# One fused attention and mixture-of-experts kernel: the FFN weights are turned and split one fill a step inside attention, and the weights part goes

## What was changed

The weights block is gone. The weights are cut into 49 fills of one PSUM bank: 41 of them are made in attention and 8 at the start of the route block.

- In attention, from step 8 on, SyncE loads one fill a step into one of two `raw` buffers; TensorE turns it (four transposes) into the next bank of `ring`, so that five turns share the two banks instead of four; VectorE writes the high part and then the low part. The fills are the down projections of 8 experts, the shared down projection (4), the shared gate/up (6), the experts' gate/up (22) and the router (1).
- The down projections of the other 8 experts are turned at the start of route, ahead of and between its first transposes, through four banks; ScalarE writes the high part, VectorE the low part.
- The spare rows of `token_rows` (32 writes of 128 KB) are written in steps 1 to 4 of attention.
- The order within a step is new on all four engines. On TensorE unit 5's turn and on GpSimd `normalize` of units 3 to 5 move into the next step, on ScalarE the copy of unit 2 too, and on VectorE `low_probs` is two instructions, the first of them a step earlier.
- To make room, `p_t`, `o_hi` and `o_lo` have one buffer each, `x_in`, `x_res` stand in for `xn`, `x_sum`, the staging of the attention weights lies in the FFN's weight tiles, and the constants of route are filled in route. VectorE's loop over the sequences is written out, GpSimd's and ScalarE's in part.

The diff, cut to its core (the new orders on ScalarE and GpSimd left out):

```diff
-        pt1 = sb("pt1", [P, KVS, TT, G, P], fp32)
-        o_hi, o_lo = sb("o_hi", [P, STEPS, G, SEQ], fp16), sb("o_lo", [P, STEPS, G, SEQ], fp16)
+        words = KVS * TT * G * P
+        pt1, spent = spare[:, 0:words].rearrange("p (j t g n) -> p j t g n", j=KVS, t=TT, g=G), spare[:, words:].bitcast(fp16)
+        halves = KVS * 2 * G * P
+        p_t = spent[:, 0:halves].rearrange("p (j s g n) -> p j s g n", j=KVS, s=2, g=G)
+        o_hi, o_lo = [spent[:, halves + i * G * SEQ:halves + (i + 1) * G * SEQ].rearrange("p (g n) -> p g n", g=G)
+                      for i in range(2)]
+        DEEP = 2
+        raw = sb("raw", [P, DEEP, 2 * D], fp32)
...
-                sp.wait_ge(s_p_lo, per_step(b, p, 1, 1))
-                if not before_step(b, p, 2):
-                    sp.wait_ge(s_heads, per_step(b, p - 2, TT, 1))
-                sp.dma_start_transpose(p_t[:, p % 2].rearrange("p j s g n -> p (j s g) n"),
+                sp.wait_ge(s_p_lo, per_step(b, p, KVS, KVS))
+                if not before_step(b, p, 1):
+                    sp.wait_ge(s_heads, per_step(b, p - 1, TT, 1))
+                sp.dma_start_transpose(p_t.rearrange("p j s g n -> p (j s g) n"),
                                        p_parts[:].rearrange("p j s g n -> p (j s g n)")).then_inc(s_p_t, 16)
...
+            def clear_spare(part):
+                if part == 0:
+                    sp.wait_ge(s_raw_clear, 1)
+                n = len(spare_rows) // STEPS
+                for rows in spare_rows[part * n:(part + 1) * n if part < STEPS - 1 else None]:
+                    sp.dma_start(rows, raw[:, 0, 0:D].bitcast(fp16)).then_inc(s_spare, 16)
+            def load_weights(k):
+                if k == 0:
+                    sp.wait_ge(s_spare, 16 * len(spare_rows))
+                if k >= DEEP:
+                    sp.wait_ge(s_raw_t, k - DEEP + 1)
+                for where, source in units[k].loads(raw[:, k % DEEP]):
+                    sp.dma_start(where, source).then_inc(s_raw[k % DEEP], 16)
             def sequence(b):
@@ -208,6 +263,8 @@
                     if is_step(b, p + 1):
                         turn_heads(b, p + 1, 0)
                     turn_probs(b, p)
+                    if 1 <= b * STEPS + p <= STEPS:
+                        clear_spare(b * STEPS + p - 1)
                     if is_step(b, p + 1):
                         turn_heads(b, p + 1, 1)
                     if p == 1:
@@ -217,8 +274,10 @@
                             store(b - 1)
                     if p == 2 and b + 2 < n_seq:
                         load_next(b + 1)
-                    if p == 3 and b + 1 < n_seq:
-                        load_residual(b + 1)
+                    if fill_of(b, p + AHEAD) is not None:
+                        load_weights(fill_of(b, p + AHEAD))
+                    if p == 0 and b:
+                        load_residual(b)
...
+            def split_weights(b, p):
+                k = fill_of(b, p)
+                if k is None:
+                    return
+                dve.wait_ge(s_raw_t, k + 1)
+                for bank, high, low in units[k].parts(ring[turn_slot[b * STEPS + p, None]]):
+                    ins = dve.tensor_scalar(high, bank, W_SCALE, None, ALU.mult)
+                ins.then_inc(s_raw_hi, 1)
+                dve.wait_ge(s_raw_hi, k + 1)
+                for bank, high, low in units[k].parts(ring[turn_slot[b * STEPS + p, None]]):
+                    ins = dve.scalar_tensor_tensor(low, bank, W_SCALE, high, ALU.mult, ALU.subtract)
+                ins.then_inc(s_raw_lo, 1)
...
-            def step(b, p, after, norm, later):
+            def step(b, p, after, norm, later, weights=False):
                 back, zero, one, two = is_step(b, p - 1), is_step(b, p), is_step(b, p + 1), is_step(b, p + 2)
-                if back:
-                    heads_lo(b, p - 1, 1)
                 if zero:
-                    low_probs(b, p)
-                    maxima(b, p, 5)
-                    recips(b, p, 3)
+                    low_probs(b, p, 1)
                 if two:
                     multiply(b, p + 2, 0)
                 if one:
                     maxima(b, p + 1, 0)
+                if zero:
+                    recips(b, p, 3)
+                if weights:
+                    split_weights(b, p - 1)
+                if one:
                     maxima(b, p + 1, 1)
                 if zero:
                     recips(b, p, 4)
+                    recips(b, p, 5)
+                if one:
+                    recips(b, p + 1, 0)
                 if later and p == 3:
                     norm_moments(b + 2)
                 if back:
                     add_heads(b, p - 1)
-                if zero:
-                    recips(b, p, 5)
+                if two:
+                    multiply(b, p + 2, 1)
                 if after and p == 2:
                     result_stats(b - 1)
                 if norm and p == 1:
                     low_xn(b + 1)
                 if one:
-                    recips(b, p + 1, 0)
-                if two:
-                    multiply(b, p + 2, 1)
-                if one:
                     maxima(b, p + 1, 2)
                     recips(b, p + 1, 1)
                 if zero:
                     heads_lo(b, p, 0)
+                if norm and p == 0:
+                    norm_apply(b + 1)
                 if one:
                     maxima(b, p + 1, 3)
                     maxima(b, p + 1, 4)
-                if norm and p == 0:
-                    norm_apply(b + 1)
                 if after and p == 2:
                     result_moments(b - 1)
+                if one:
+                    low_probs(b, p + 1, 0)
+                    maxima(b, p + 1, 5)
+                if zero:
+                    heads_lo(b, p, 1)
                 if one:
                     recips(b, p + 1, 2)
...
+            def wait_slot(b, p, u):
+                before = turn_before[b * STEPS + p, u]
+                if before is not None and before[1] is None:
+                    pe.wait_ge(s_raw_lo, fill_of(0, before[0]) + 1)
+                elif before is not None:
+                    pe.wait_ge(s_free, copied_by(0, *before))
+            def turn_weights(b, p):
+                k = fill_of(b, p)
+                if k is None:
+                    return
+                pe.wait_ge(s_raw[k % DEEP], 16 * (k // DEEP) + 16 * len(units[k].loads(raw[:, k % DEEP])))
+                wait_slot(b, p, None)
+                for out_, in_, rows in units[k].turns(ring[turn_slot[b * STEPS + p, None]], raw[:, k % DEEP]):
+                    last = pe.transpose(out_, in_, ident32[0:rows, 0:rows])
+                last.then_inc(s_raw_t, 1)
             def prob_transposes(b, p, u):
                 j, t, h0, heads, keys = unit[u]
                 pe.wait_ge(s_norm, per_step(b, p, UNITS, u + 1))
-                if u >= 4:
-                    pe.wait_ge(s_free, copied_by(b, p, u - 2))
-                elif not before_step(b, p, 1):
-                    pe.wait_ge(s_free, copied_by(b, p - 1, u + 2))
+                wait_slot(b, p, u)
                 for i in range(4):
                     kb, h = divmod(i, heads)
-                    last = pe.transpose(ring[u % 2][:, i * P:(i + 1) * P],
+                    last = pe.transpose(ring[turn_slot[b * STEPS + p, u]][:, i * P:(i + 1) * P],
                                         probs[:, u, h * keys + kb * P:h * keys + (kb + 1) * P], ident32[:])
                 last.then_inc(s_full, 1)
...
-            def step(b, p, parity):
+            def step(b, p, parity, weights=True):
                 back, zero, one, two = is_step(b, p - 1), is_step(b, p), is_step(b, p + 1), is_step(b, p + 2)
                 if zero:
                     score(b, p, 3)
+                if back:
+                    prob_transposes(b, p - 1, 5)
+                if zero:
                     score(b, p, 4)
+                if weights:
+                    turn_weights(b, p - 1)
                 if back:
                     heads_second(b, p - 1)
+                if zero:
+                    score(b, p, 5)
                 if two:
                     project(b, p + 2, 0, parity)
-                if zero:
-                    score(b, p, 5)
+                if one:
+                    score(b, p + 1, 0)
                 if back:
                     out_projection(b, p - 1, 0)
                 if one:
-                    score(b, p + 1, 0)
+                    score(b, p + 1, 1)
+                if back:
+                    out_projection(b, p - 1, 1)
                 if zero:
                     prob_transposes(b, p, 2)
-                if one:
-                    score(b, p + 1, 1)
-                if zero:
-                    prob_transposes(b, p, 3)
-                if back:
-                    out_projection(b, p - 1, 1)
                 if two:
                     project(b, p + 2, 1, parity)
                 if zero:
-                    prob_transposes(b, p, 4)
```

(180 more changed lines are left out.)

364 lines of the change are left out of this document (122 added, 242 removed).

## What the kernel has to compute

```python
def attn(x, Wq, Wkv, Wo):                       # 32 query heads, 8 key/value heads, 64 wide
    q, k, v = split_heads(x @ Wq, x @ Wkv)
    q, k = rope(q), rope(k)
    scores = where(causal, -inf, q @ k.T * 64 ** -0.5)
    return (softmax(scores) @ v) @ Wo
def ffn(x, gate_w, expert_gate_up, expert_down, shared_gate_up, shared_down, shared_gate_vec):
    # 16 experts of width 176, top 4 of them for each row; shared expert of width 704
    combine = top4_normalised(softmax(x @ gate_w.T))
    shared = silu_mul(x @ shared_gate_up.T) @ shared_down.T * sigmoid(x @ shared_gate_vec.T)
    for w_gu, w_d, cw in experts:
        acc += (silu_mul(x @ w_gu.T) @ w_d.T) * cw[:, None]
    return shared + acc
x = x + attn(layernorm(x), Wq, Wkv, Wo)
x = x + ffn(layernorm(x), gate_w, expert_gate_up, expert_down, shared_gate_up, shared_down, shared_gate_vec)
```

## Baseline

| | before |
|---|---|
| time, median of 3 runs | 1730.32 us (1728.27 to 1730.38) |
| profiled execution: its time | 1729.36 us |
| profiled execution: its span | 1727.6 us |
| PE busy | 1562.9 us, 90% |
| ACT busy | 1311.9 us, 76% |
| DVE busy | 1164.1 us, 67% |
| POOL busy | 1144.0 us, 66% |
| mean granted clock | 0.949 |

### Profiler output for the unedited kernel

How to read it: one execution, slowest core, us unless ns; L and a number is a source line. 1 busy time by engine, 2 the same in 40 slices (tenths; PEclk the granted TensorE clock), 3 DMA queues, 4 the chain that set the end, 5 groups by cost and what they waited for, 6 DMA issues and landing times. The chain is left out here.

```text
span 1727.6 us, 42223 instructions
## 1 busy us (share of the span) xinstructions
PE 1562.9 (90%) x12404; PEld 1072.6 (62%) x12405; DVE 1164.1 (67%) x2643; ACT 1311.9 (76%) x4488; POOL 1144.0 (66%) x1200
## 2 busy tenths in 40 slices
PE   4899999999999999999999965688796999999995
PEld 2566666666666666666666644344455777777753
DVE  4777777787787777778777644556664444457756
ACT  4999999999999999999999933444433666666631
POOL 4989999998999999999999710366570000057546
PEclk8999999999999999999999965789898999999997
DMA  7555444555555555546555466633343433368733
GB/s 176 96 98 107 105 104 104 116 105 102 109 110 100 96 113 111 107 99 116 110 94 106 90 139 149 226 111 134 111 143 102 128 122 127 123 200 242 223 108 116
DMA packets 459871, 214.99 MB, mean 124 GB/s; under 512 B 362844, under 2 KB 450029, under 8 KB 459757
## 3 DMA queue, kind: packets, MB, share of 16 engines
q1 hardware_dynamic: 447469, 179.84, 45.0%
q0 software_dynamic: 12288, 33.57, 6.5%
HBM read 70.73 MB, written 54.53 MB: 73 GB/s over the span
## 5 line engine op out<-in xcount | busy, mean ns | idle before, releaser
L300 POOL TENSOR_TENSOR probs<-probs,inverse 128x512 f32<-128x512 f32 x384 | 464.6, 1215 | 30.2 <-DVE inverse L573 30.0
L411 ACT ACTIVATE probs<-scores,bias 128x128 f32<-128x128 f32 (+1 forms) x1024 | 419.5, 418 | 12.5
L1494 POOL DMA_INDIRECT xt<-expert_results,placeu_all x128 | 125.4, 980 | 297.7 <-DMA expert_results<-e_y 254.4
L567 DVE TENSOR_REDUCE negmax<-scores 128x2 f32<-128x512 f32 (+1 forms) x384 | 251.5, 681 | 7.6 <-PE scores L733 7.4
L560 DVE TENSOR_TENSOR products<-proj,table 128x640 f32<-128x640 f32 x256 | 197.5, 812 | 57.3 <-PE proj L714 57.3
L1072 POOL DMA_INDIRECT token_rows<-rows,placeu x128 | 129.4, 1011 | 157.4 <-DVE placeu L1224 120.7
L281 POOL TENSOR_TENSOR rotated<-products 128x320 f32<-128x320 f32 x256 | 215.2, 862 | 27.2 <-DVE products L560 27.1
L733 PE MATMUL scores<-heads_t 128*128 128x128 f16 (+1 forms) x2048 | 229.1, 247 | 0.0
L288 POOL TENSOR_TENSOR stacked<-rotated,stacked 128x640 f16<-128x640 f32 x128 | 180.8, 1413 | 46.2 <-ACT stacked L396 46.1
L713 PE MATMUL proj<-wq_hi,xn_t 128*128 128x512 f16 x512 | 191.1, 386 | 18.2 <-DVE wkv_lo L549 14.0
L411 ACT ACTIVATION_READ_ACCUMULATOR probs<-scores,bias 128x1 f32 x1024 | 204.1, 199 | 0.0
(11 more groups left out here) (216 smaller groups left out, 3510.9 us busy)
## 6 DMA issues: line engine op xcount, KB each, us to landing
e_x_in<-token_rows SPq DMA_DIRECT2D x160, 128.0 KB
expert_results<-e_y SPq DMA_DIRECT2D x160, 128.0 KB
token_rows<-zeros SPq DMA_DIRECT2D x64, 128.0 KB, 1.9
gu<-_ffn_expert_gate_up_dram SPq DMA_DIRECT2D x16, 352.0 KB
x_in<-in_L_attn_x_dram SPq DMA_DIRECT2D x16, 256.0 KB, 3.0
x_res<-in_L_attn_x_dram SPq DMA_DIRECT2D x16, 256.0 KB, 3.1
x_scratch<-x_out SPq DMA_DIRECT2D x16, 256.0 KB, 2.4
x<-x_scratch SPq DMA_DIRECT2D x8, 512.0 KB, 4.6
```

The lines of the kernel that those rows point to most:

```text
L300: pool.tensor_tensor(pr, pr, inverse[:, u, 0:heads].unsqueeze(2).broadcast_to([P, heads, keys]), ALU.mult).then_inc(s_norm, 1)
L411: last = act.activation(probs[:, u, h * keys:(h + 1) * keys], scores[u % 3][:, h * keys:(h + 1) * keys], ACT.Exp, bias=bias[:, u, h:h + 1] ...
L567: dve.tensor_reduce(negmax[:, u, 0:heads], scores[u % 3][:, :].rearrange("p (h k) -> p h k", k=keys), AX.X, ALU.max, negate=True).then_inc ...
```

## Measured

The edit cost 2.3% of the run time.

| | before | after |
|---|---|---|
| time, median | 1730.35 us (1728.27 to 1732.74, 4 runs) | 1769.98 us (1766.5 to 1771.83, 4 runs) |
| span of the profiled execution | 1727.6 us | 1764.7 us |

The ratio is 1.023, with a 95% interval of 1.0214 to 1.0247: the kernel became slower by 2.3%.

What follows compares the result with a forecast made beforehand. Attention was taken to be bound by TensorE and ScalarE at once. The terms -70 + 25 + 8 + 6 - 3 = -34 us gave 1696 us, between 1672 and 1722, faster with a chance of 0.91.

Steps and rivals of the forecast that it cites:

- what goes: Between attention and the router's first load: removing the weights block, which nothing of the router overlaps, takes out about 70 us.
- the term of 8 us: In attention: spare rows' 4 MB, weight loads, single buffers and new order add 8 us, a guess at queueing.
- almost no room: TensorE in attention: busy 915 of 937 us, so 41 turns of 0.6 us each are charged, 25 us.
- A step was put at 15.7 us: Attention: 64 steps in about 1003 us, so a step is some 15.7 us.
- Eight late turns: Start of route: eight turns, paced by VectorE's 0.69 us each, delay the router by about 6 us.
- a warmer TensorE: Router: starting behind a busy TensorE rather than at clock 0.56, its stretch may shorten by 3 us.
- The way to the other side: Attention: TensorE tied to VectorE, single-buffered heads; 1.2 us in each of 64 steps, 77 us, about 1740 us; slower: 0.07.

## Review

### Why the prediction was wrong

**The main cause.** The change took 68.8 us out, as meant, and two waits of TensorE for DMAs that SyncE issued late gave back about 70 us. Both go away when only the order of SyncE's list is changed. (1) The weight load of the second step of each sequence stood behind the transpose of `xn`, whose operand VectorE writes late in that step; TensorE stood 3.8 us for it, once in each of ten sequences, and the step grew by 5.2 us. With the loads issued one step earlier and nothing else changed, 1769.98 us became 1718.99 us; with the load only moved ahead of that transpose, 1714.37 us. (2) Eight writes of spare rows in each of four steps, 4.3 to 5.4 us of issuing, stood ahead of the transpose of the heads that the next scores need; moved behind it, the kernel took 1751.77 us, 18.2 us less. With the loads one step earlier and the spare rows moved it took 1700.22 us, 0.982 of before (0.9799 to 0.9845). In that kernel attention still ends 33.6 us later than before.

**Right: what goes.** About 70 us were to come out with the weights block, because nothing of the router overlapped it. From attention's last addition to the router's first load it was 72.1 us and is 3.3 us.

**Wrong, the step that failed: the term of 8 us for the spare rows, the weight loads, the single buffers and the new order, "a guess at queueing".** Attention grew by 100.5 us; less about 12 us for the turning of the fills (below), this term measured some 88 us. It was one small lump, and left out that one engine issues these DMAs in a fixed order, each behind the semaphore waits of those before it. The two waits of TensorE that come of this order, with what they bring with them, are 66.9 us of attention's 100.5 us: its last addition starts at 1103.0 us, and at 1036.0 us with both orders put right.

The trace of before could have pointed at it: there, too, the transpose of `xn` waits in SyncE's list, with nothing urgent behind it. From the timelines of before, SyncE's and VectorE's:

```profile
364.15 2.19 SPq L194 DMA_TRANSPOSE heads_t<-stacked  x1
368.21 1.23 SPq L185 DMA_TRANSPOSE xn_t<-xn_parts  x1
...
366.83 0.69 DVE L600 SCALAR_TENSOR_TENSOR x_sum<-heads_out,x_res 128x512 f32<-128x512 f32 x1 [1.08 <-PE heads_out L782]
367.44 0.15 DVE L573 RECIPROCAL inverse<-sums 128x2 f32<-128x2 f32 x1
367.51 0.67 DVE L530 SCALAR_TENSOR_TENSOR xn_parts<-xn,xn_parts 128x512 f16<-128x512 f32 x1
```

SyncE is blocked from 366.3 to 368.2 there, and whatever stands behind that entry is issued later still, although the DMA engines' mean share in attention was only 0.53 to 0.56. The new order made the wait longer: the transpose starts 1.4 us behind the start of VectorE's addition before and 3.8 us behind it after (346.91 and 350.70), as VectorE's `multiply` for a later step, two instructions, now stands between the addition and the writing of `xn_parts`. How much of the load's delay would go with VectorE's old order alone was not tried.

The Trainium skill's page "DMA: Bandwidth & Descriptors", section "Rules for kernel authors", advises to issue a DMA early and to wait on its semaphore late; the run with the loads one step ahead agrees, with 51.0 us. The same page, section "Issuing engines are not separate DMA queues", calls the time that a sequencer takes to initiate a DMA usually small beside the DMA itself. For one write of spare rows that is so here, 0.45 us of issuing and 1.9 us until it has landed; but eight in a row took 4.2 to 5.4 us, and in front of a transfer that was waited for, they cost 18.2 us over four steps.

**Wrong in size: TensorE was said to have almost no room, so that the 41 turns were charged 25 us.** In the kernel with both orders put right, a sequence with four fills takes 61.9 us on average and one without 60.7 us (two of these): 0.3 us for a fill, about 12 us for all 41, with VectorE's two instructions of 0.66 and 0.69 us in it. In the kernel before the same sequences already differ by 0.4 us, so 12 us is rather too much than too little. A busy share of 98% did not mean that there was no room, since it counts matmuls whose ends overlap: the four turns add 1.7 us to the busy time of the weight loads in a sequence, but only 0.7 us to that of the matmuls (60.4 against 59.7 us). Before, the weight loads were busy 624 us of the 937 us in which the matmuls were busy 915 us. The Trainium skill's page "Trainium Kernel Development and Optimization", section "Best Practices", says to judge the distance to the roofline by the share of peak arithmetic and by the busy share of the weight loads, and not by that of the matmuls; here these shares were 67% for the weight loads against 98%, and the turns fitted at half of their price.

**Under-sized: what is left of the 8 us term without the two waits, about 22 us of the 33.6 us.** With both orders put right, the first addition of the out projection starts 4.2 us later than before, the first four distances take 2.0 us more, the last three 3.9 us more, and the ten sequences with fills 20.5 us more, some 8 us of it beyond the fills' 12 us. The four sequences without fills or spare rows add 3.0 us. Which of the moved instructions or single buffers costs what was not separated. That 25 and 8 us, 33 us in sum, come so near to the 33.6 us is luck: the first was twice too large and the second, even without the two waits, less than half of what it should have been.

**A reading that was off.** A step was put at 15.7 us, attention's end divided by 64. From one addition to the next it is 14.9 us before, as the time ahead of the first addition (65.6 us) is no step; no term of the sum hangs on it.

**The router's side.** Eight late turns were to cost 6 us and a warmer TensorE to give back 3 us; the part from the router's first load to the end became 5.4 us longer, and the granted clock of its stretch went only from 0.91 to 0.93. In the kernel with both orders put right it was 5.2 us longer.

**The way to the other side that was named** had five turns on two banks tying TensorE to VectorE, and single-buffered heads, at all 64 steps, with an end at about 1740 us. The end was slower for another reason: banks and buffers are untouched in the kernel that took 1700.22 us.

### What to carry to other kernels

Before a DMA is put into an engine's fixed list, read that engine's issue timeline: what is ahead of the new entry in the same step, how late the semaphores that those entries wait for come, and how long the issuing itself takes. A transfer whose operand is free early and which is needed at the start of the next step goes ahead of any entry with a late wait, or a step earlier; bulk writes that nobody waits for go behind the transfers that an engine waits for. When a kernel gets slower and its busy engines all show a lower share, look for a wait that recurs at one place in the period, by the distances between one instruction's executions.

### What the runs showed of the hardware

A wait of some 4 us mostly cost TensorE more than itself. Busy time of the kernel after around one wait for a weight load, from 351.96 to 355.84 us (columns: the stretch, its length, PE, PEld, DVE, ACT, POOL, then granted clock, DMA share, GB/s):

```profile
340.00:352.00 12.00, 11.96 (x103) 8.92 (x101) 10.91 (x22) 11.84 (x46) 10.77 (x11) 1.00 0.41 78
352.00:356.00 4.00, 0.16 (x1) 0.16 (x2) 2.13 (x3) 3.42 (x13) 3.39 (x4) 1.00 1.03 253
356.00:362.00 6.00, 6.00 (x26) 2.42 (x26) 1.30 (x4) 1.91 (x6) 1.04 (x1) 0.72 0.13 28
362.00:372.00 10.00, 10.00 (x90) 7.79 (x89) 8.55 (x20) 8.63 (x37) 9.13 (x10) 1.00 0.64 132
```

The granted clock was 1.00 (2.4 GHz) up to the wait, then 0.72 on average over the next 6 us, a mix of 1.2 and 2.4 GHz, and 1.00 again behind that. Where TensorE waited 4.00 us for the heads, four turns then took 1.06 us instead of the 0.60 us that they take at full clock, that is the lower level:

```profile
75.11 1.06 PE L842 MATMUL ring<-m_ident,probs 128*128 128x128 f32 x4
...
87.70 0.60 PE L842 MATMUL ring<-m_ident,probs 128*128 128x128 f32 x4
```

Nine of the ten waits for a weight load, of 3.4 to 4.3 us, had such a fall of the granted clock during or just behind them. Behind the tenth, a wait of 3.41 us that ended at 757.11 us, the clock stayed at 1.00:

```profile
753.00:758.00 5.00, 1.59 (x13) 0.99 (x12) 2.37 (x4) 4.15 (x14) 3.90 (x5) 1.00 1.01 236
758.00:764.00 6.00, 6.00 (x46) 3.65 (x43) 3.68 (x7) 3.88 (x15) 2.27 (x3) 1.00 0.09 17
```

That step took 18.4 us, 3.5 us more than the same step with the load a step earlier, which is about the wait itself. The nine others took 5.1 us more on average. The length of the wait alone did not decide: the clock fell with a wait of 3.37 us and held with one of 3.41 us. The Trainium skill's page "TensorE: Matmul & The Clock Gate", Part 1, has the array at half clock when it has been idle and at full clock after sustained work; nine of the ten waits agree, the one shown above with 1.00, 0.72 and 1.00.
